# Second layer's attention units reordered so that half of the tokens finish early, with their projection, norm, routing and experts placed in the last units

## The chip, the cores and the metric

The kernel runs on all 8 cores of one Trainium2 chip, two cores to each of four batches. Each core takes all 1024 tokens of its batch through the first layer, and returns the result of one half of the tokens (512, its "own" ones). The cores do not talk to each other. The time is that of the slowest core, in microseconds of the device. A core has TensorE (PE in the rows), VectorE (DVE), ScalarE (ACT), GpSimd (POOL) and SyncE (SP, which issues the transfers here). They run side by side and are ordered by semaphores alone; each runs its own instructions strictly in the order in which they are written.

## What is computed

Two layers, each with layer norm, attention with residual, layer norm and a second block with residual. The change is in the second layer. Cut to it (x is 4 x 1024 x 128, 16 heads of 8, 8 experts of which 2 are taken for each token):

```python
h = _layernorm(x) * (1 + ca) + sa
x = x + ga * attention(h)            # 16 heads; q, k with rotation; softmax over all 1024 keys; ctx @ Wo + bo
h = _layernorm(x) * (1 + cb) + sb
logits = h @ router_w.T              # 8 experts
probs = softmax(logits)
topk_vals, topk_idx = top_k(probs, 2)
topk_w = topk_vals / (topk_vals.sum(-1) + 1e-06)
expert_out = einsum('nh,eho->eno', h, expert_weights)
out = ((combined + remap_bias) * weights).sum(axis=0)   # of the two chosen experts
x = x + gb * out
```

## The kernel before, in words

A tile is 128 tokens, so a core has 8 tiles of keys and 4 of its own queries. The second layer's attention goes in 8 units (`UNITS`). A unit is one group of four heads (`NG` = 4 groups) and one half of the own queries (two tiles, `QT`). In the kernel before, unit `u` takes the group `u // 2` and the half `u % 2`. So each half is complete only with unit 6 or 7.

The loop `for k in range(-LEAD, STEPS1)` is written out once for each engine and has 64 steps from 0 on (8 to a unit, `US`) and 11 ahead of it (`LEAD`). In step k:

- TensorE makes the scores of which maxima are taken, 11 steps ahead (`max1_item(k + 11)`, two matmuls of 512 columns), for one query tile against 512 keys of two heads at a time. VectorE reduces them (`row_max1`). The last maxima are those of step 52.
- TensorE makes the value products of step k - 1 (`pv1_items`) and then the turned scores of step k + 1 (`st1_items(2k + 2)`). ScalarE makes the exponentials of step k, two of 128 x 512 (`expd1`). TensorE waits with the value products for both exponentials of their step, and with the scores for the first exponential of step k.
- At steps 6, 14, ... (`ROWS_AT`) the maxima of a unit are turned into rows (`max1_to_rows`) and copied by ScalarE. At steps 10, 18, ..., 58 (`CTX_AT`) the finished context of a unit is transposed (`ctx_transposes`), after ScalarE's copy `o1_raw`, and VectorE divides it by the sums (`ctx_out`, into `ctx1`).

Maxima, rows and contexts share two pairs of PSUM banks, `banks[0]` and `banks[3]`, in turns (`pair_uses1`, `pair_free1`). The list `USES1` fixes who takes the next one, and TensorE waits until the use before the last has been read. In a step with a row or a context the maximum's scores come last in the step, and in the step behind it they come behind the value product.

After the loop follows one chain over all four tiles: `ctx_transposes(7)`, `ctx_out(7)`, transposes of `ctx1`, ScalarE's copy `ctxT`, the projection (`wo1_mm`), residual and statistics on VectorE, the inverse root in nine small operations (`scales`), the normalised `h` (`normal`), transposes, scale and shift on ScalarE (`hT_d`), the router (`lg_mm`), the order of the experts (`beats`, `oh1`), the weights (`coef`) and a term of the bias (`bias_tok`). TensorE runs 15 matmuls on zeros (`stay_busy(15)`) behind the projection. Then it makes the eight experts' outputs of each tile, in two matmuls of 512 columns. VectorE multiplies and adds the experts of tiles 1 and 3. ScalarE makes the products of tiles 0 and 2 (`prod`), of which GpSimd adds those of tile 0 and VectorE those of tile 2 in one long reduction. Each tile is multiplied by the gate `mod1[:, 1, :]`, added to `x_own` and sent out.

## Time and profile before

| | |
|---|---|
| runs of the kernel before | 521.96 and 522.25 us, median 522.1 |
| profiled execution: its time | 522.3 us |
| its span on the slowest core (2) | 520.5 us, TensorE's mean granted clock 0.959 |
| spans of cores 0 to 7 | 517.7, 519.1, 520.5, 518.9, 517.5, 513.4, 516.9, 517.1 us |
| busy: TensorE, VectorE, ScalarE, GpSimd | 89%, 60%, 44%, 35% |
| GpSimd in the last 100 us, in slices of 13 us | at most 2 tenths |

The profile is that of one execution, on its slowest core. Times are in us from the start of the span. The busy share of TensorE says little by itself, since matmuls overlap and their ends are modelled; the clock of TensorE that was granted is given for stretches, as a share of full speed. What comes before the second layer's attention loop ends at about 384 us and is not touched. A row of the timeline has the start, the busy time, the engine, the line, the operation, what it writes and reads, the number of instructions merged into it, and in brackets how long the engine had been idle and whom it waited for.

### The profile page before, as it was taken

The page shows a single profiled execution, that of the slowest core. Times are in us where ns is not written, and L with a number is a line of the kernel's source. Part 1 is how long each engine was busy: PE and PEld are TensorE (multiplying, and loading weights), DVE is VectorE, ACT ScalarE, POOL GpSimd, SP SyncE. Part 2 cuts the span into 40 slices and gives each one's busy share as a digit, 9 for nine tenths or more (in the row PEclk, how much of TensorE's full clock was granted, in tenths as well). Part 3 has the DMA queues.
Part 4 walks back from the last instruction along what each step waited for, and adds up shares of the span by engine and source line. Part 5 has one row for each costly group of instructions (what it writes and reads, how often), then busy time and mean ns, then how long its engine had stood idle before and what let it go on. Part 6 is the DMA issues. An engine that isn't in the chain of part 4 may idle for free.

```text
span 520.5 us, 9253 instructions; the slowest of 8 cores (513.4 to 520.5 us)
## 1 busy us (share of the span) xinstructions
PE 464.1 (89%) x3623; PEld 217.4 (42%) x3623; DVE 312.9 (60%) x648; ACT 231.3 (44%) x398; POOL 184.0 (35%) x192
## 2 busy tenths in 40 slices
PE   1889999899999999999999998998898888887784
PEld 1434443444444434443447575667432222222241
DVE  5653646746546445364471576772898888886057
ACT  2534343344443433433432221053343888888703
POOL 3034637729648388294671221211050000000002
PEclk9999999999999999999999897997986999999977
DMA  6786001001001010010101000000036000000000
GB/s 143 176 214 194 1 2 43 2 1 42 3 3 42 1 42 2 3 42 3 41 1 43 2 0 1 9 2 0 0 110 209 1 1 3 1 1 1 3 1 20
DMA packets 23763, 18.35 MB, mean 35 GB/s; under 512 B 11884, under 2 KB 19884, under 8 KB 23592
## 3 DMA queue, kind: packets, MB, share of 16 engines
q1 hardware_dynamic: 23720, 17.76, 12.8%
q8 instruction: 29, 0.48, 0.4%
q14 instruction: 14, 0.11, 0.1%
HBM read 14.82 MB, written 2.93 MB: 34 GB/s over the span
## 4 chain that ended last, share of the span: by engine, by line
PE 69%; DVE 13%; ACT 8%; issue 5%; POOL 3%; DMA 1%; SPq 0%; ACTq 0%; DVEq 0%; POOLq 0%
PE banks L686 67%; POOL room L592 3%; ACT room L1426 3%; ACT room L1236 3%; DVE part_max L1568 2%; ACT room L1288 2%; DVE pmax L1914 1%; PE banks L690 1%; DMA x<-in_x 1%; DVE room L1686 1%; DVE room L1990 1%; DVE h L1505 1%; DVE room L1457 1%; PE banks L1180 1%; DVE x_own L1457 1%
## 5 line engine op out<-in xcount | busy, mean ns | idle before, releaser
L686 PE MATMUL banks<-room 50*128 50x256 bf16 (+15 forms) x1418 | 253.6, 429 | 21.4 <-ACT room L1288 4.6
L592 POOL TENSOR_TENSOR room<-room 128x512 f32<-128x512 f32 (+5 forms) x161 | 160.4, 999 | 299.9 <-ACT room L1444 122.1
L686 PEld LDWEIGHTS banks<-room 128*64 128x64 f32 (+5 forms) x1418 | 80.9, 134 | 151.1 <-issue 68.8
L1288 ACT ACTIVATE room<-banks 128x1024 f32<-128x1024 f32 (+1 forms) x96 | 77.8, 810 | 148.1 <-PE banks L686 139.9
L1568 DVE TENSOR_REDUCE part_max<-banks 128x2 f32<-128x1024 f32 (+2 forms) x96 | 91.3, 958 | 74.7 <-PE banks L686 74.4
L1914 DVE TENSOR_REDUCE pmax<-banks 128x2 f32<-128x1024 f32 x64 | 74.9, 1220 | 5.3 <-PE banks L686 5.1
L1426 ACT ACTIVATE room<-banks 128x512 f32<-128x512 f32 x128 | 69.5, 598 | 12.3 <-PE banks L686 10.2
L1236 ACT ACTIVATE room<-banks 128x512 f32<-128x512 f32 (+3 forms) x80 | 45.8, 574 | 44.6 <-PE banks L686 37.3
L686 PE MATMUL banks<-room,v 128*9 128x256 f32 x512 | 40.5, 388 | 2.8 <-ACT room L1236 1.8
L686 PE MATMUL banks<-hT,w_qkv 128*128 128x512 f32 x64 | 32.7, 638 | 0.2 <-ACT hT L1239 0.2
L686 PE MATMUL banks<-room,ones_bf 64*128 64x512 bf16 (+1 forms) x192 | 32.0, 325 | 0.0
L686 PE MATMUL banks<-idle 128*128 128x512 bf16 x105 | 31.9, 440 | 0.0
L686 PE MATMUL banks<-masks 64*128 64x64 bf16 (+1 forms) x512 | 31.6, 203 | 0.0
L686 PEld LDWEIGHTS banks<-masks 64*128 64x128 bf16 x512 | 24.1, 94 | 17.9 <-issue 8.7
L1559 DVE CAST room<-room 128x512 bf16<-128x512 f32 x16 | 6.8, 428 | 28.1 <-ACT room L1236 28.1
L1553 DVE COPY room<-banks 128x512 f32<-128x512 f32 x16 | 11.1, 691 | 11.8 <-PE banks L686 11.8
L686 PE MATMUL banks<-w_out,room 128*128 128x128 f32 x128 | 16.9, 290 | 0.5 <-DVE room L1457 0.5
L686 PEld LDWEIGHTS banks<-idle 128*128 128x128 bf16 x105 | 11.1, 111 | 14.4 <-issue 7.4
L686 PEld LDWEIGHTS banks<-w_qkv,hT 128*128 128x128 f32 x128 | 15.0, 191 | 4.6 <-DVE room L1553 4.5
L686 PEld LDWEIGHTS banks<-hT,w_qkv 128*128 128x128 f32 x64 | 11.4, 198 | 13.0 <-issue 13.0
L686 PE MATMUL banks<-w_qkv,hT 128*128 128x128 f32 x128 | 16.7, 282 | 0.0
L686 PEld LDWEIGHTS banks<-w_out,room 128*128 128x128 f32 x128 | 15.6, 200 | 2.3 <-issue 1.3
(286 smaller groups left out, 365.1 us busy)
## 6 DMA issues: line engine op xcount, KB each, us to landing
room<-softmax_inverses SPq DMA_DIRECT2D x14, 256.0 KB, 3.9
room<-k_stack SPq DMA_DIRECT2D x3, 512.0 KB, 6.1
w_qkv<-in_L_attn_w_qkv SPq DMA_DIRECT2D x6, 224.0 KB, 5.8
k_stack<-room SPq DMA_DIRECT2D x6, 192.0 KB
mask_in<-in_attention_mask SPq DMA_DIRECT2D x1, 1024.0 KB, 7.4
rope<-rope_constants SPq DMA_DIRECT2D x1, 1024.0 KB, 10.7
room<-q_stack SPq DMA_DIRECT2D x3, 256.0 KB, 7.5
q_stack<-room SPq DMA_DIRECT2D x6, 96.0 KB
```

The lines of the kernel that those rows point to most:

```text
L592: return pool.tensor_tensor(dst, a, b_, op)
L686: return pe.matmul(dst, lhsT, rhs, start=start, stop=stop)
L690: last = pe.transpose(dst[:, t * P:(t + 1) * P], src[:, t, :], eye)
L1180: last = pe.transpose(dst[:, t * P:(t + 1) * P], o_raw[u % 2][:, t * P:(t + 1) * P], eye)
L1236: return act.activation(dst, src, ACT.Copy)
L1288: act.activation(dst, banks[1][:, :, lo:HALF], ACT.Exp, scale=SCALE0).then_inc(sem("expd"), 1)
L1426: act.activation(ring1[n % RING1], bank[ST1_BANK[n % 3]], ACT.Exp, scale=SCALE).then_inc(sem("expd1"), 1)
L1457: return dve.tensor_tensor(dst, a, b_, op)
L1553: dve.tensor_copy(kT[n % 2][:, half_cols(c)], bank[projection_bank(n, 1, c)]).then_inc(sem("k_evac"), 1)
L1559: dve.tensor_copy(q_bf[:, half_cols(c)], qT[n % 2][:, half_cols(c)]).then_inc(sem("qb_cast"), 1)
L1568: dve.reduce_max(part_max[:, :, t, c], banks[max_pair(n, m)][:, :, 0:w], AX).then_inc(sem("row_max"), 1)
L1914: dve.reduce_max(pmax1[:, :, g, QT * (u % 4) + t, c], banks[(0, 3)[USE1["max", m] % 2]][:, :, :], AX).then_inc(sem("row_max1"), 1)
```

## The change

- The units are reordered by two tables: `HEADS1` gives the group of heads and `PART1` the half of the queries. The units 0, 2, 3 and 4 are the first half, so it is complete behind unit 4's context at step 42.
- Two new uses of the pairs: at step 44 TensorE transposes the first half's context and VectorE copies it; at step 48 TensorE projects it, VectorE adds it to the residual and, behind the maximum of that step, takes the statistics. The context of unit 6 no longer uses a pair.
- When the maxima are over (step 53), VectorE normalises the first half. TensorE transposes it at step 55 and routes it at step 56; ScalarE makes the small exponential behind its work of step 56; VectorE orders and weighs the experts. TensorE makes the experts' outputs of tile 0 in four pieces of 256 columns at steps 57 to 60, those of tile 1's first four experts at step 63 and behind the loop. VectorE mixes tile 0 (`mix_tile(0)`) and adds tile 1's bias term ahead of the last context.
- Behind the loop the chain goes over two tiles. The rest of tile 1's experts come behind the second projection; ScalarE makes tile 1's products and TensorE adds them up by matmuls with the identity (`add_products`), with 4 matmuls on zeros behind them instead of 15.
- Of tiles 2 and 3, VectorE adds experts 0 to 3 straight into `x_own`; ScalarE makes the products of 4 to 7 and of the bias, TensorE adds them up, and VectorE adds the sums last.
- The gate is multiplied into the expert weights once, on GpSimd, behind the first unit's maxima. So the products by the gate at the end go, and GpSimd has no work at the end.

The core of the diff:

```diff
 ROWS_AT = {US * (u + 1) + 1: u for u in range(UNITS)}
 CTX_AT = {US * (u + 1) + 2: u for u in range(UNITS - 1)}
+HEADS1 = (0, 0, 1, 2, 3, 1, 2, 3)
+PART1 = (0, 1, 0, 0, 0, 1, 1, 1)
+PART_DONE = max(u for u in range(UNITS) if PART1[u] == 0) + 1
+CTXT_AT, OUT_AT, NORMAL_AT, ROUTE_AT = 44, 48, 55, 56
+EXPERTS_AT = {57: 0, 58: 1, 59: 2, 60: 3, 63: 4}
+HT_BANK, LG_BANK, CTX_BANK = (0, 5), (1, 2), {6: 6, 7: 5}
...
-    return slice(u % 2 * QU, u % 2 * QU + QU)
+    return slice(PART1[u] * QU, PART1[u] * QU + QU)
...
-        if k in CTX_AT:
+        if k in CTX_AT and CTX_AT[k] not in CTX_BANK:
             order.append(("ctx", CTX_AT[k]))
+        if k == CTXT_AT:
+            order.append(("ctxT", 0))
+        if k == OUT_AT:
+            order.append(("out", 0))
...
+EX_BANK = ((7, 0), (1, 6), (3, 4), (0, 6))
+EX_SUM = {1: 7, 2: 1, 3: 5}
...
+            pool.wait_ge(sem("row_max1"), US)
+            tt(experts[:, :, :], experts[:, :, :], mod1[:, 1, :].unsqueeze(1).to_broadcast([P, E, D]), ALU.mult).then_inc(sem("x_own"), 1)
...
-                elif m % (2 * US) == 0:
-                    pe.wait_ge(sem(f"stack{u // 2}"), 32)
+                elif m % US == 0 and HEADS1.index(HEADS1[u]) == u:
+                    pe.wait_ge(sem(f"stack{HEADS1[u]}"), 32)
```

```diff
             for k in range(-LEAD, STEPS1):
-                row_or_ctx = k + LEAD in ROWS_AT or k in CTX_AT
-                behind = k + LEAD - 1 in ROWS_AT or k - 1 in CTX_AT
+                row_or_ctx = k + LEAD in ROWS_AT or k in CTX_AT or k in (CTXT_AT, OUT_AT)
+                behind = k + LEAD - 1 in ROWS_AT or k - 1 in CTX_AT or k - 1 in (CTXT_AT, OUT_AT)
                 if not row_or_ctx and not behind:
                     next_max(k)
                 if k + LEAD == 1:
@@ -1196,6 +1243,15 @@
                     stay_busy(1 if k + LEAD < 6 else 2, bank[5])
                 if k > 0:
                     pv1_items(k - 1)
+                if k == NORMAL_AT:
+                    pe.wait_ge(sem("ln_d"), QT)
+                    pe.wait_ge(sem("row_max1"), STEPS1)
+                    part_transposes(bank[HT_BANK[0]], h, 0).then_inc(sem("lnd_mm"), 1)
+                if k == ROUTE_AT:
+                    route_part(bank[LG_BANK[0]], 0)
+                    pe.wait_ge(sem("x_own"), 2)
+                if k in EXPERTS_AT:
+                    two_experts(EXPERTS_AT[k])
...
-                    ctx_transposes(CTX_AT[k], pair_free1("ctx", CTX_AT[k])[:, 0, :])
+                    u = CTX_AT[k]
+                    ctx_transposes(u, bank[CTX_BANK[u]] if u in CTX_BANK else pair_free1("ctx", u)[:, 0, :])
+                if k == CTXT_AT:
+                    dst = pair_free1("ctxT", 0)
+                    pe.wait_ge(sem("ctx1"), PART_DONE)
+                    part_transposes(dst[:, 0, :], ctx1, 0).then_inc(sem("ctxT_mm"), 1)
+                if k == OUT_AT:
+                    out_part(pair_free1("out", 0)[:, 0, :], 0)
...
+            two_experts(5)
+            ctx_transposes(UNITS - 1, bank[CTX_BANK[UNITS - 1]])
...
+            part_transposes(bank[2], ctx1, 1).then_inc(sem("ctxT_mm"), 1)
+            out_part(bank[3], 1)
+            half_experts(1, 1)
+            pe.wait_ge(sem("end_dve"), 1)
+            add_products(1, E)
+            stay_busy(4, bank[2])
             pe.wait_ge(sem("ln_d"), TH)
...
+            part_transposes(bank[HT_BANK[1]], h, 1).then_inc(sem("lnd_mm"), 1)
+            route_part(bank[LG_BANK[1]], 1)
+            for t in range(QT, TH):
                 for a in range(2):
-                    last = mm(bank[END_BANKS[t][a]], hT[:, t * P:(t + 1) * P], experts[:, 4 * a:4 * a + 4, :].rearrange("p e d -> p (e d)"))
-                last.then_inc(sem("ex_mm"), 1)
+                    half_experts(t, a)
+            for t in range(QT, TH):
+                add_products(t, GH + 1)
```

```diff
+                if k == ROUTE_AT:
+                    route_exp(0)
...
+            act.wait_ge(sem("ctxT_mm"), 2)
+            copy(ctxT[:, QU:], bank[2][:, 0:QU]).then_inc(sem("ctxT"), 1)
+            act.wait_ge(sem("coef"), 1)
+            products(1, range(E))
+            act.wait_ge(sem("lnd_mm"), 2)
+            act.activation(hT[:, QU:2 * QU], bank[HT_BANK[1]][:, 0:QU], ACT.Identity, bias=mod_col[:, 1, 3:4], scale=mod_col[:, 1, 4:5]).then_inc(sem("hT_d"), 1)
+            route_exp(1)
+            act.wait_ge(sem("coef"), 3)
+            for t in range(QT, TH):
+                products(t, range(GH, E))
+                act.wait_ge(sem("coef"), 4)
+                act.activation(prod[:, t % 2, GH, :], mod1[:, 1, :], ACT.Copy, scale=bias_tok[:, t:t + 1]).then_inc(sem("prod"), 1)
```

```diff
+            def mix_tile(t):
+
+                dve.wait_ge(sem("ex_mm"), 2 * t + 1)
+                bias_to(t)
+                for e in range(0, E, 2):
+                    if e == GH:
+                        dve.wait_ge(sem("ex_mm"), 2 * t + 2)
+                    add_to(moe, t, e + 1, first=e == 0)
+                    add_to(x_own, t, e)
+                dve.wait_ge(sem("moe_sum"), sums[0])
+                tt(x_own[:, t, :], x_own[:, t, :], moe[:, t, :], ALU.add).then_inc(sem("end_dve"), 1)
...
+                if k == CTXT_AT:
+                    dve.wait_ge(sem("ctxT_mm"), 1)
+                    dve.tensor_copy(ctxT[:, 0:QU], banks[(0, 3)[USE1["ctxT", 0] % 2]][:, 0, 0:QU]).then_inc(sem("ctxT"), 1)
+                if k == OUT_AT:
+                    dve.wait_ge(sem("x_own"), 1)
+                    residual_part(0, banks[(0, 3)[USE1["out", 0] % 2]][:, 0, :])
...
+                if k == OUT_AT:
+                    statistics(x_own, range(QT))
+                if k == STEPS1 - LEAD:
+                    normal_part(0)
+                    dve.wait_ge(sem("lnd_mm"), 1)
+                    dve.tensor_scalar(hT[:, 0:QU], bank[HT_BANK[0]][:, 0:QU], mod_col[:, 1, 4:5], mod_col[:, 1, 3:4], ALU.mult, ALU.add).then_inc(sem("hT_d"), 1)
```

```diff
+                    order_experts(0, bank[LG_BANK[0]])
+                    weigh_experts(0)
             dve.wait_ge(sem("coef"), 2)
-
-            for e in range(E):
-                for t in END_ON_DVE:
-                    src = bank[END_BANKS[t][e // 4]][:, (e % 4) * D:(e % 4 + 1) * D]
-                    if e == 0:
-                        dve.wait_ge(sem("ex_mm"), EX_ORDER.index(t) + 1)
-                        dve.tensor_scalar(moe[:, t, :], src, coef[:, t, 0:1], bias_tok[:, t:t + 1], ALU.mult, ALU.add).then_inc(sem("moe_sum"), 1)
-                    else:
-                        dve.wait_ge(sem("moe_sum"), 2 * e - 1 + END_ON_DVE.index(t))
-                        dve.scalar_tensor_tensor(moe[:, t, :], src, coef[:, t, e:e + 1], moe[:, t, :], ALU.mult, ALU.add).then_inc(sem("moe_sum"), 1)
-
-            def finish(t):
-                link(tt(moe[:, t, :], moe[:, t, :], mod1[:, 1, :], ALU.mult))
-                tt(x_own[:, t, :], x_own[:, t, :], moe[:, t, :], ALU.add).then_inc(sem("end_dve"), 1)
-
-            dve.wait_ge(sem("moe_sum"), 2 * E)
-            for t in END_ON_DVE:
-                finish(t)
-
-            dve.wait_ge(sem("prod"), 2)
-            link(dve.reduce_sum(moe[:, END_ON_ACT[1], :], prod[:, 1, :, :].rearrange("p e d -> p d e"), AX))
-            finish(END_ON_ACT[1])
+            mix_tile(0)
+            bias_to(1)
+            ctx_out(UNITS - 1, bank[CTX_BANK[UNITS - 1]])
+
+            residual_part(1, bank[3])
+            statistics(x_own, range(QT, TH))
+            normal_part(1)
+            order_experts(1, bank[LG_BANK[1]])
+            weigh_experts(1)
+            dve.wait_ge(sem("coef"), 4)
+            dve.wait_ge(sem("ex_mm"), 2 * QT + 1)
+            for e in range(GH):
+                for t in range(QT, TH):
+                    if (e, t) == (0, QT + 1):
+                        dve.wait_ge(sem("ex_mm"), 2 * QT + 3)
```

What it moves on the engines is seen at three places. Rows are the instructions in the order written, merged where they repeat. Line numbers of the kernel before and of the changed one differ: L1914 and L1984 are the same reduction, L1457 and L1527 the same two-input operation, L686 and L691 the same matmul call, L690 and L1194 the same transposes, L1180 and L1189 those of a context.

First VectorE, from the context of unit 4 (step 42) to that of unit 5 (step 50), before:

```order
L1931 RECIPROCAL den<-banks 128x8 [waits ctx_raw]
L1457 TENSOR_TENSOR ctx<-banks,den 128x2x32 [waits dve_chain]
L1914 TENSOR_REDUCE pmax<-banks 128x2 [waits s1_mm,ctx1]
L1914 TENSOR_REDUCE pmax<-banks 128x2 [waits s1_mm] x2
L1923 TENSOR_REDUCE nmax<-pmax 128x4x2 [waits mrow1_mm,row_max1]
L1924 CAST nmax_hl<-nmax 128x4x2 [waits dve_chain]
L1457 TENSOR_TENSOR nmax_hl<-nmax,nmax_hl 128x4x2 [waits dve_chain]
L1914 TENSOR_REDUCE pmax<-banks 128x2 [waits s1_mm] x5
L1931 RECIPROCAL den<-banks 128x8 [waits ctx_raw]
```

and in the changed kernel, from the second maximum behind the context of unit 4 on to the last maximum ahead of that of unit 5:

```order
L2095 COPY room<-banks 128x256 [waits ctxT_mm]
L1984 TENSOR_REDUCE pmax<-banks 128x2 [waits s1_mm]
L1993 TENSOR_REDUCE nmax<-pmax 128x4x2 [waits mrow1_mm,row_max1]
L1994 CAST nmax_hl<-nmax 128x4x2 [waits dve_chain]
L1527 TENSOR_TENSOR nmax_hl<-nmax,nmax_hl 128x4x2 [waits dve_chain]
L1984 TENSOR_REDUCE pmax<-banks 128x2 [waits s1_mm] x3
L1527 TENSOR_TENSOR x_own<-x_own,banks 128x256 [waits wo1_mm,x_own]
L1984 TENSOR_REDUCE pmax<-banks 128x2 [waits s1_mm,x_c]
L1563 BN_STATS stats<-x_own 128x6 x2
L1566 BN_AGGR mv<-stats 128x2 [waits dve_chain]
L1566 BN_AGGR mv<-stats 128x2
L1984 TENSOR_REDUCE pmax<-banks 128x2 [waits s1_mm,dve_chain]
```

Among the same maxima there are now a copy of 128 x 256, an add of 128 x 256, and two pairs of statistics instructions; the copy and the add wait for TensorE.

Next TensorE, from the value product of step 54 on, through steps 55 to 57, before (9 x 256 is a value product, 128 x 256 turned scores):

```order
L686 MATMUL banks<-room,v 9x256 [waits expd1]
L686 MATMUL banks<-room,v 9x256 x3
L686 MATMUL banks<-room 128x256 [waits expd1,mrow1]
L686 MATMUL banks<-room 128x256 x3
L686 MATMUL banks<-room,v 9x256 [waits expd1]
L686 MATMUL banks<-room,v 9x256 x3
L686 MATMUL banks<-room 128x256 [waits expd1]
L686 MATMUL banks<-room 128x256 x3
L686 MATMUL banks<-room,v 9x256 [waits o1_raw,expd1]
L686 MATMUL banks<-room,v 9x256 x3
L686 MATMUL banks<-room 128x256 [waits expd1]
L686 MATMUL banks<-room 128x256 x3
```

and in the changed kernel:

```order
L691 MATMUL banks<-room,v 9x256 [waits expd1]
L691 MATMUL banks<-room,v 9x256 x3
L1194 MATMUL banks<-consts,h 128x128 [waits row_max1,ln_d]
L1194 MATMUL banks<-consts,h 128x128
L691 MATMUL banks<-room 128x256 [waits expd1,mrow1]
L691 MATMUL banks<-room 128x256 x3
L691 MATMUL banks<-room,v 9x256 [waits expd1]
L691 MATMUL banks<-room,v 9x256 x3
L691 MATMUL banks<-router,hT 128x8 [waits hT_d]
L691 MATMUL banks<-router,hT 128x8
L691 MATMUL banks<-room 128x256 [waits expd1,x_own]
L691 MATMUL banks<-room 128x256 x3
```

Two transposes, which wait for the normalised tiles (`ln_d`), stand ahead of the last unit's first scores, and the router's two matmuls stand behind the next value product.

Last TensorE behind the last context, before:

```order
L690 MATMUL banks<-consts,ctx 128x128 [waits ctx1]
L690 MATMUL banks<-consts,ctx 128x128 x3
L686 MATMUL banks<-attn_w,room 128x128 [waits ctxT]
L686 MATMUL banks<-attn_w,room 128x128 x3
L686 MATMUL banks<-idle 128x512 x15
L690 MATMUL banks<-consts,h 128x128 [waits ln_d]
L690 MATMUL banks<-consts,h 128x128 x3
L686 MATMUL banks<-router,hT 128x8 [waits hT_d]
L686 MATMUL banks<-router,hT 128x8 x3
L686 MATMUL banks<-experts,hT 128x512 x6
L686 MATMUL banks<-experts,hT 128x512 [waits lg_sub]
L686 MATMUL banks<-experts,hT 128x512
```

and in the changed kernel:

```order
L691 MATMUL banks<-attn_w,room 128x128 [waits ctxT]
L691 MATMUL banks<-attn_w,room 128x128
L691 MATMUL banks<-experts,hT 128x512
L691 MATMUL banks<-room,consts 128x128 [waits prod,end_dve]
L691 MATMUL banks<-room,consts 128x128 [waits prod] x7
L691 MATMUL banks<-idle 128x512 x4
L1194 MATMUL banks<-consts,h 128x128 [waits ln_d]
L1194 MATMUL banks<-consts,h 128x128
L691 MATMUL banks<-router,hT 128x8 [waits hT_d]
L691 MATMUL banks<-router,hT 128x8
L691 MATMUL banks<-experts,hT 128x512 x4
L691 MATMUL banks<-room,consts 128x128 [waits prod] x10
```

The chain is on two tiles instead of four; an expert product, eight sums and four matmuls on zeros stand where fifteen on zeros stood, and four expert products of 512 columns and ten sums follow the router in the place of eight expert products.

## Rows read from the trace of the kernel before

**Rows 1.** Timeline of VectorE, core 2, one unit of the loop with maxima.

```profile
437.94 0.21 DVE L1931 RECIPROCAL den<-banks 128x8 f32<-128x8 f32 x1 [1.14 <-PE banks L1180]
...
444.17 4.62 DVE L1914 TENSOR_REDUCE pmax<-banks 128x2 f32<-128x1024 f32 x4 [0.49 <-PE banks L686]
449.89 0.21 DVE L1931 RECIPROCAL den<-banks 128x8 f32<-128x8 f32 x1 [1.10 <-PE banks L1180]
```

**Rows 2.** Timeline, the last eleven steps, which have no maxima.

```profile
478.34 0.18 DVE L1457 TENSOR_TENSOR nmax_hl<-nmax,nmax_hl 128x8 bf16<-128x8 f32 x1
...
481.45 0.40 PE L686 MATMUL banks<-room 50*128 50x256 bf16 x4 [1.59 <-ACT room L1426]
...
485.69 0.62 PE L686 MATMUL banks<-room,v 128*9 128x256 f32 x8
...
486.25 0.39 PE L686 MATMUL banks<-room 50*128 50x256 bf16 x4
...
486.57 0.62 PE L686 MATMUL banks<-room,v 128*9 128x256 f32 x8
486.67 4.32 ACT L1426 ACTIVATE room<-banks 128x512 f32<-128x512 f32 x8 [0.16 <-PE banks L686]
...
491.04 0.62 PE L686 MATMUL banks<-room,v 128*9 128x256 f32 x8 [0.46 <-ACT room L1426]
```

**Rows 3.** Timeline, the closing chain behind the loop.

```profile
493.23 0.66 PE L690 MATMUL banks<-consts,ctx 128*128 128x128 f32 x4 [0.63 <-DVE ctx L1457]
...
494.58 2.01 PE L686 MATMUL banks<-attn_w,room 128*128 128x128 f32 x8 [0.69 <-ACT room L1236]
...
496.68 0.69 DVE L1457 TENSOR_TENSOR x_own<-x_own,banks 128x512 f32<-128x512 f32 x1 [3.50 <-PE banks L686]
...
498.72 0.17 DVE L1500 TENSOR_SCALAR nvar<-mv 128x4 f32<-128x4 f32 x1
...
500.50 1.12 DVE L1505 TENSOR_SCALAR h<-x_own,mv,rstd 128x128 f32<-128x128 f32 x4
...
501.68 0.66 PE L690 MATMUL banks<-consts,h 128*128 128x128 f32 x4 [1.04 <-DVE h L1505]
...
503.20 1.06 PE L686 MATMUL banks<-router,hT 128*128 128x8 f32 x8 [0.87 <-ACT hT L1239]
...
504.30 0.19 DVE L1959 TENSOR_REDUCE m<-banks 128x4 f32<-128x32 f32 x1 [2.68 <-PE banks L686]
...
506.12 0.19 DVE L1969 TENSOR_REDUCE m<-lg 128x4 f32<-128x32 f32 x1
...
507.81 0.41 DVE L1987 TENSOR_SCALAR room<-banks,coef,bias_tok 128x128 f32<-128x128 f32 x1
...
509.86 3.70 DVE L1990 SCALAR_TENSOR_TENSOR room<-banks,coef,room 128x128 f32<-128x128 f32 x14
...
511.66 1.90 ACT L1444 ACTIVATE room<-banks,coef 128x128 f32<-128x128 f32 x7
...
518.25 0.29 DVE L1457 TENSOR_TENSOR x_own<-x_own,room 128x128 f32<-128x128 f32 x1
```

**Rows 4.** Timeline: prices; last row a window's busy times, third number from the end PEclk.

```profile
308.83 0.41 DVE L1584 COPY room<-banks 128x256 f32<-128x256 f32 x1
...
510.19 0.19 PEld L686 LDWEIGHTS banks<-experts,hT 128*128 128x128 f32 x1 [0.24 <-issue]
...
510.62 0.19 PEld L686 LDWEIGHTS banks<-experts,hT 128*128 128x128 f32 x1 [0.24 <-issue]
...
505.00:506.00 1.00, 1.00 (x2) 0.34 (x1) 0.93 (x3) 0.00 (x0) 0.00 (x0) 0.50 0.00 0
```

**Rows 5.** Timeline: first maxima, last load's issue; then the page's loads (median to landing).

```profile
384.37 9.24 DVE L1914 TENSOR_REDUCE pmax<-banks 128x2 f32<-128x1024 f32 x8
...
395.68 0.47 SPq L571 DMA_DIRECT2D room<-q_stack  x1
...
room<-q_stack SPq DMA_DIRECT2D x3, 256.0 KB, 7.5
```

201 lines of the change are left out of this document (117 added, 84 removed).

## The prediction

> **What bounds the kernel now.** I read the spans by core first, then the last 80 us of core 2 (the slowest, 520.5 us in the table above) in order of time, VectorE's rows before TensorE's. The change touches only the second layer's attention loop and what follows, so three stretches count.
>
> The first is the loop while maxima are still taken (steps up to 52). The reader is to see in [rows 1] that VectorE sets the pace. A unit repeats every 11.95 us (437.94 to 449.89). In it VectorE reduces eight times, each some 1.16 us (4.62 us for four, the idle time ahead of them in brackets), works on the small maxima and the context, and is idle only twice: 0.49 us behind the row of maxima and 1.10 us ahead of the context. Both idle pieces stand where something other than a maximum uses one of the two PSUM pairs that TensorE and VectorE hand to each other. TensorE cannot run ahead there, as each maximum waits until the use before the last of the pairs is read.
>
> The second is the last eleven steps, which have no maxima. VectorE has ended its last small reduction at 478.5 and then waits for the context of step 58 [rows 2]. ScalarE sets the pace: eight exponentials in 4.32 us, two to a step, so 1.08 us a step. TensorE needs 0.56 us from a value product's start to the next scores' start and 0.32 us from there to the next value product, 0.88 us a step when it waits for nothing, so 0.20 us of slack. The last value product ends at 491.66 (491.04 + 0.62).
>
> The third is the closing chain, one engine after another [rows 3]. From 491.66 to 507.81 it goes through context, transposes, projection, residual, statistics, scales, normalising, transposes, router, order and weights. From 507.81 the eight experts of four tiles are mixed; the last add ends at 518.54 (518.25 + 0.29) and the output transfer ends the span 2.0 us later.
>
> **The change, part by part.**
>
> *Order of units.* Units 3 to 6 take other heads or halves, with the same shapes and counts. Group 2 is now wanted at maximum 24 instead of 32, group 3 at 32 instead of 48. The last load of the groups is issued at 395.68, and its kind lands 7.5 us behind its issue (median), near 404; VectorE's first maximum is at 384.37, and 24 of 1.16 us end at 412 at the earliest [rows 5]. So the order costs nothing; if a load were late, it would cost only by what it passes 412.
>
> *Two new uses of the pairs, at steps 44 and 48.* At 44 TensorE transposes two context tiles and VectorE copies them; at 48 TensorE projects two tiles and VectorE adds them to the residual and, behind one more maximum, takes two tiles' statistics. VectorE's own work is a 128x256 copy of 0.41 us [rows 4] and gap, 0.44; an add of the same size, 0.45; and statistics at most 0.8 (the whole stretch of residual and statistics for four tiles is 2.04 us, 496.68 to 498.72 [rows 3]). That is 1.7. Each use may also cost the bubble of 1.10 us that the context has [rows 1]: 3.9 in all. It may cost less than the work: the next context comes two steps after 48, and its bubble of 1.10 can swallow the statistics, which leaves 0.9. Since TensorE issues the maximum behind the product in the steps that follow such a use, it arrives there somewhat late, but it also needs less than two full steps to come back. I take the work and one bubble, **+2.8** (0.9 to 3.9).
>
> *Insertions in the last eleven steps.* VectorE runs the normalising chain of two tiles from 478.5: scales 1.78 (498.72 to 500.50) and two of four tiles of the 1.18 us that follow, 0.6 [rows 3]. That ends at 480.9. TensorE's transposes of two tiles (0.66 for four [rows 3], so 0.44 at most) then end by 481.4, and the scores of the last unit start at 481.45 now, having waited 1.59 us for ScalarE [rows 2]; so step 55 hides them. If that cover were gone they would cost 0.4. At step 56 the router's product delays the scores and, more, ScalarE's small exponential waits for VectorE's subtraction: two exponentials last 1.08, while value product, router (half of 1.10) and two small VectorE operations need about 1.6, then the exponential itself; 0.7 in all. Behind it in ScalarE's queue stand all later exponentials, so this shifts the rest. At step 57 the delay hides the first expert product. An expert product of 512 columns is two instructions, spaced 0.43 us at full clock (510.19, 510.62) [rows 4], so it lasts 0.86, and one of 256 columns half of that, 0.43; at half clock each lasts twice as long. At 58, 59, 60 and 63 it exceeds the slack of 0.20 by 0.23 each, 0.9. The sixth stands behind the last value product, beside ScalarE's copy of it. **+1.6**, with ends 0.9 (insertions of 3.1 less eleven slacks of 0.20) and 3.4 (all of them and the stall in full).
>
> *The closing chain on two tiles.* Halved where it goes by tiles, with a fixed part where small: transposes and copy 1.35 (493.23 to 494.58) to 0.9; projection 2.10 to 1.0; residual and statistics 2.04 to 1.2; normalising 1.18 to 0.6; transposes and shift 1.52 to 0.95; router 1.10 to 0.6; order 1.82 (504.30 to 506.12) to 1.4. Scales 1.78 and weights 1.69 stay [rows 3]. Sum **-4.4**. What was before it must be done: VectorE's mixing of tile 0 (weights from about 484.5 on, a late context, then ten operations of 0.27) ends near 491, the context of the last unit comes near 494.
>
> *The mixing.* Before, 507.81 to 518.54, 10.73 us. After, VectorE has eight adds of 0.264 (fourteen in 3.70 us), 2.1; ScalarE has ten products of 0.27 (seven in 1.90) from 0.3 ahead, done at +2.7 [rows 3]; TensorE adds each as it comes, and one sum, one VectorE add and their handovers are 0.75. So +3.5, if the expert products are there: four of 0.86 at full clock end 3.4 us behind the router, and the coefficients come 3.1 us behind it. **-7.2**. The long reduction over eight products and the products by the gate go. The gate is multiplied into the expert weights on GpSimd, which has no other work from there on and some 50 steps until the first expert product, so at nothing; without that cover the multiply would cost its own time once.
>
> *The clock.* From 505 to 506 TensorE ran at a granted 0.50, its level of 1.2 GHz [rows 4]. What it had done before was thin: it waited 0.63 to 1.04 us at several handovers [rows 3]. At that level four expert products last 6.9 us instead of 3.4, and the end comes 2.5 later. Where the fifteen fillers stood there are now one expert product, eight sums and four fillers; at half clock those end about 1.3 behind the normalised tiles. Ends 0 and +3.8; I take **+1.5**, since the slowest core was one that had the half clock in the closing chain.
>
> The Trainium skill, "TensorE: Matmul & The Clock Gate", section "HAM oscillation — how this bites in real kernels", says that waits between bursts of matmuls throttle the array, so that each burst starts cold. This speaks against four fillers in the place of fifteen; by it the clock term is its upper end, and the time the second rival's.
>
> Sum: 520.5 + 2.8 + 1.6 - 4.4 - 7.2 + 1.5 = 514.8. The profiled execution took 522.3, 1.8 above its span, and is 0.2 above the median of the runs, 522.1. So 514.8 + 1.8 - 0.2 = **516.4 us**.
>
> **The rivals.**
>
> 1. *The two new uses bring no bubble.* For it: VectorE never idles for three reductions behind a context, so TensorE has come back by then [rows 1]. Against: the bubble of 1.10 us stands in each unit. Then the middle costs 0.9 to 1.7 instead of 2.8: 514.9. If the clock also stays full, 513.4.
> 2. *Half clock through the whole closing chain.* For it the 0.50 of [rows 4]; against it, sums and one product now fill part of the time. The clock term is 3.8: 518.7.
> 3. *Slower: half clock already in the last eleven steps.* At half clock a step of TensorE is 2 x 0.88 = 1.76 against ScalarE's 1.08, 0.68 more in each of eight steps, 5.4, and five expert products cost another 0.43 each, 2.2: 7.6 in all, 524.0. It decides against the change (more than 522.1) from about six of those eight steps on. Against it: TensorE is busier there than before, and its pace before was that of full clock [rows 2].
> 4. *The first half is not done in time*, so that the early work stands ahead of the last context on VectorE. The margin is 3 us by the working above; each us beyond it costs one. If it were late by 6 us: 516.4 + 3 = 519.4.
>
> **How the numbers follow.** My forecast 0.50, rival 1 0.22, rival 2 0.20, rival 3 0.04, rival 4 0.04. The range 513.0 to 520.3 takes in the first, second and fourth and half of the bounds' width at either end. A measurement of this kernel can tell about 2% from no change, 10.4 us: below 511.7 only if all terms go to their low ends and one more is missing, 0.05; above 532.5 nothing here reaches, 0.02; within, 0.93.
>
> **What would show it.** In the profile after: VectorE's reductions end near 481.3 instead of 478 (two more idle pieces of about 0.5 to 1.1 us, ahead of a copy and of an add of 128x256); the last value product ends near 496; from there to the first of the last eight adds about 11.8 us instead of 16.15; from there to the last add about 3.5 to 5 instead of 10.73; granted clock 0.50 in part of the last 12 us. It is wrong if the last unit's scores wait for the normalised tiles, if ScalarE idles over 1 us a step between 57 and 61, or if the last sums wait for the expert products by more than 2.5 us.

## The result and the profile after

| | before | changed |
|---|---|---|
| median | 521.79 us (16 runs) | 519.46 us (17 runs) |
| ratio | | 0.9958, 95% interval 0.9939 to 0.9978 |
| span of the profiled execution's slowest core | 520.5 (core 2) | 517.1 (core 1) |

In some executions some cores are granted a lower clock over a long time and take longer; the medians of this table include these executions, while the ratios, and the times and stretches further down, leave such executions or cores out.

The time fell by 2.3 us; the forecast was 5.7. By the measure of 2% this is no change, as forecast, and 519.46 lies in the range. Two stretches cost over 2 us more than forecast, so I split the span of the two slowest cores at six marks: VectorE's first reduction of the layer, the fifth and the sixth context (RECIPROCAL), the end of the last value product, the end of the weights, and the last add.

| stretch | before, core 2 | changed, core 1 | difference | forecast |
|---|---|---|---|---|
| up to the first reduction | 384.37 | 385.28 | +0.9 | 0 |
| to the fifth context | 77.57 | 79.67 | +2.1 | 0 |
| to the sixth context | 11.96 | 13.56 | +1.6 | +2.8 |
| to the end of the last value product | 17.76 | 21.65 | +3.9 | +1.6 |
| to the start of the mixing | 16.15 | 11.63 | -4.5 | -4.4 |
| to the last add | 10.73 | 3.27 | -7.5 | -7.2 and +1.5 |
| to the span's end | 1.99 | 2.03 | 0.0 | 0 |

They add up to the 3.4 us by which the spans differ. The 0.9 us of the first row are no work of the change: the first reduction starts anywhere from 380.8 to 385.0 us on the eight cores before, and from 380.9 to 385.3 after. The two closing stretches came out as forecast or shorter. The rest of this text is about the second and the fourth row. The second is larger on most cores than on the slowest: the same stretch is 75.5 to 77.6 us over the eight cores before and 79.0 to 79.7 after.

The timeline of VectorE at the end of the first unit's maxima, before, core 2:

```profile
393.85 0.18 DVE L1924 CAST nmax_hl<-nmax 128x8 bf16<-128x8 f32 x1
```

and in the changed kernel, core 1:

```profile
394.80 0.17 DVE L1993 TENSOR_REDUCE nmax<-pmax 128x8 f32<-128x16 f32 x1
395.00 2.22 DVE L1994 CAST nmax_hl<-nmax 128x8 bf16<-128x8 f32 x1
397.25 0.18 DVE L1527 TENSOR_TENSOR nmax_hl<-nmax,nmax_hl 128x8 bf16<-128x8 f32 x1
```

and the timeline of GpSimd there:

```profile
394.85 2.34 POOL L605 TENSOR_TENSOR experts<-experts,mod 128x1024 f32<-128x1024 f32 x1 [2.40 <-DVE pmax L1984]
```

The CAST of 128x8 elements is 2.22 us long and ends with GpSimd's multiply of the experts by the gate (397.22 against 397.19). The same CAST of the next unit, beside nothing, is 0.18 us long (407.39 on core 4), as the first one was before the change. Everything of the first unit hangs on it: the rows, ScalarE's copy, the first scores.

The middle in the changed kernel, VectorE on core 1, between the two contexts (before: [rows 1] without the copy and the add):

```profile
464.95 0.21 DVE L2001 RECIPROCAL den<-banks 128x8 f32<-128x8 f32 x1 [1.10 <-PE banks L1189]
...
467.81 0.42 DVE L2095 COPY room<-banks 128x256 f32<-128x256 f32 x1
...
474.98 0.42 DVE L1527 TENSOR_TENSOR x_own<-x_own,banks 128x256 f32<-128x256 f32 x1 [0.85 <-PE banks L691]
475.44 1.23 DVE L1984 TENSOR_REDUCE pmax<-banks 128x2 f32<-128x1024 f32 x1
476.58 0.47 DVE L1563 BATCH_NORM_STATS2 stats<-x_own 128x6 f32<-128x128 f32 x2
477.09 0.25 DVE L1566 BATCH_NORM_AGGREGATE mv<-stats 128x2 f32<-128x6 f32 x2
477.37 1.23 DVE L1984 TENSOR_REDUCE pmax<-banks 128x2 f32<-128x1024 f32 x1
478.51 0.20 DVE L2001 RECIPROCAL den<-banks 128x8 f32<-128x8 f32 x1
```

The copy has no bubble ahead of it, the add one of 0.85, and the sixth context none: its 1.10 has been filled with the statistics. The busy times of 0.42, 0.42 and 0.72 and the 0.85, less the 1.10, are 1.3; the other 0.3 is most likely lost between the reductions: one that follows another directly adds 1.16 us, one that stands alone is 1.23 long.

TensorE in the last eleven steps, core 1 (before: [rows 2]):

```profile
485.61 0.44 PE L1194 MATMUL banks<-consts,h 128*128 128x128 f32 x2 [0.99 <-DVE h L1575]
486.21 0.40 PE L691 MATMUL banks<-room 50*128 50x256 bf16 x4 [0.16 <-ACT room L1489]
486.61 0.62 PE L691 MATMUL banks<-room,v 128*9 128x256 f32 x8
487.15 0.61 PE L691 MATMUL banks<-router,hT 128*128 128x8 f32 x4
487.70 0.39 PE L691 MATMUL banks<-room 50*128 50x256 bf16 x4
488.13 1.02 PE L691 MATMUL banks<-room,v 128*9 128x256 f32 x8
489.07 1.22 PE L691 MATMUL banks<-experts,hT 128*128 128x256 f32 x2
490.23 0.61 PE L691 MATMUL banks<-room 50*128 50x256 bf16 x4
```

The same value product is 0.62 us long at 486.61 and 1.02 us at 488.13; the first expert pair takes 1.22 and a later one 0.70. The windows of core 1 (the number before the last two of a row is the granted clock) say why:

```profile
486.00:488.00 2.00, 1.84 (x21) 0.90 (x20) 0.72 (x2) 1.91 (x5) 0.00 (x0) 1.00 0.00 0
488.00:490.00 2.00, 1.96 (x12) 0.65 (x10) 1.75 (x10) 1.19 (x3) 0.00 (x0) 0.55 0.00 0
490.00:492.00 2.00, 2.00 (x14) 0.55 (x14) 0.67 (x7) 1.09 (x2) 0.00 (x0) 0.59 0.00 0
492.00:494.00 2.00, 2.00 (x18) 0.74 (x17) 0.58 (x3) 1.09 (x2) 0.00 (x0) 1.00 0.00 0
```

TensorE had idled for 0.99 us behind the normalised tiles; then it ran at 1.2 GHz. Seven of eight cores show this (stretch 21.5 to 22.9 us), one, core 0, does not, and has 20.12. Before the change TensorE idled 1.59 us at this place and the clock stayed at 1.00 on all cores.

The end on core 1, VectorE (before: the last rows of [rows 3]):

```profile
511.59 0.16 DVE L1527 TENSOR_TENSOR bias_tok<-m 128x2 f32<-128x2 f32 x1
511.79 2.16 DVE L2064 SCALAR_TENSOR_TENSOR x_own<-banks,coef,x_own 128x128 f32<-128x128 f32 x8
513.86 0.47 DVE L1527 TENSOR_TENSOR x_own<-x_own,banks 128x128 f32<-128x128 f32 x2
514.77 0.29 DVE L1527 TENSOR_TENSOR x_own<-x_own,banks 128x128 f32<-128x128 f32 x1 [0.43 <-PE banks L691]
```

### The profile page after: what moved, and what is told of

Its sections match the earlier page's. It is cut to its first block, busy times and chain, and to the rows that moved or that the text cites. A ratio compares the mean times of both kernels' runs of the same rounds, so it can differ in the third digit from the quotient of the medians.

```text
span 517.1 us, 9354 instructions; the slowest of 8 cores (513.4 to 517.1 us)
## 1 busy us (share of the span) xinstructions
PE 466.8 (90%) x3654; PEld 220.3 (43%) x3654; DVE 316.4 (61%) x675; ACT 231.6 (45%) x401; POOL 182.8 (35%) x188
## 3 DMA queue, kind: packets, MB, share of 16 engines
q1 hardware_dynamic: 23720, 17.76, 12.8%
## 4 chain that ended last, share of the span: by engine, by line
PE 63%; DVE 13%; POOL 9%; ACT 7%; issue 6%; DMA 1%; SPq 0%; ACTq 0%; POOLq 0%; DVEq 0%
PE banks L691 62%; POOL room L605 9%; DVE pmax L1984 3%; ACT room L1489 3%; ACT room L1295 2%; DVE part_max L1638 2%; ACT room L1347 2%; DMA x<-in_x 1%; DVE room L1756 1%; PE banks L695 1%; DVE h L1575 1%; PE banks L1189 1%; DVE room L1527 0%; DVE stats L1563 0%; DVE nmax_hl L1994 0%
## 5 line engine op out<-in xcount | busy, mean ns | idle before, releaser
L691 PE MATMUL banks<-room 50*128 50x256 bf16 (+15 forms) x1418 | 255.5, 432 | 20.5 <-DVE pmax L1984 4.9
L605 POOL TENSOR_TENSOR room<-room 128x512 f32<-128x512 f32 (+5 forms) x158 | 157.8, 1001 | 178.3 <-PE banks L691 113.6
L691 PEld LDWEIGHTS banks<-room 128*64 128x64 f32 (+5 forms) x1418 | 81.4, 135 | 150.6 <-issue 71.9
L1347 ACT ACTIVATE room<-banks 128x1024 f32<-128x1024 f32 (+1 forms) x96 | 77.8, 811 | 148.1 <-PE banks L691 139.7
L1984 DVE TENSOR_REDUCE pmax<-banks 128x2 f32<-128x1024 f32 x64 | 75.3, 1220 | 5.6 <-PE banks L691 5.1
L691 PE MATMUL banks<-room,v 128*9 128x256 f32 x512 | 41.5, 397 | 1.6 <-ACT room L1295 1.1
L691 PE MATMUL banks<-hT,w_qkv 128*128 128x512 f32 x64 | 32.5, 634 | 0.2 <-ACT hT L1298 0.2
L691 PE MATMUL banks<-room,ones_bf 64*128 64x512 bf16 (+1 forms) x192 | 32.0, 325 | 0.0
L691 PEld LDWEIGHTS banks<-masks 64*128 64x128 bf16 x512 | 24.1, 94 | 17.9 <-issue 8.7
L691 PE MATMUL banks<-masks 64*128 64x64 bf16 (+1 forms) x512 | 31.6, 203 | 0.0
L691 PE MATMUL banks<-idle 128*128 128x512 bf16 x94 | 28.3, 432 | 0.0
L1623 DVE COPY room<-banks 128x512 f32<-128x512 f32 x16 | 11.1, 691 | 11.6 <-PE banks L691 11.6
L691 PE MATMUL banks<-w_out,room 128*128 128x128 f32 x128 | 16.9, 290 | 0.5 <-DVE room L1527 0.5
L691 PEld LDWEIGHTS banks<-w_qkv,hT 128*128 128x128 f32 x128 | 15.0, 191 | 4.6 <-DVE room L1623 4.5
L691 PEld LDWEIGHTS banks<-hT,w_qkv 128*128 128x128 f32 x64 | 11.4, 198 | 12.8 <-issue 12.8
L691 PE MATMUL banks<-w_qkv,hT 128*128 128x128 f32 x128 | 16.7, 282 | 0.0
L691 PEld LDWEIGHTS banks<-w_out,room 128*128 128x128 f32 x128 | 15.6, 200 | 2.3 <-issue 1.3
L691 PEld LDWEIGHTS banks<-room,v 128*9 128x9 f32 x512 | 7.8, 88 | 18.7 <-ACT room L1489 12.6
```

The costliest lines, as they stand in the source:

```text
L605: return pool.tensor_tensor(dst, a, b_, op)
L691: return pe.matmul(dst, lhsT, rhs, start=start, stop=stop)
L1347: act.activation(dst, banks[1][:, :, lo:HALF], ACT.Exp, scale=SCALE0).then_inc(sem("expd"), 1)
L1623: dve.tensor_copy(kT[n % 2][:, half_cols(c)], bank[projection_bank(n, 1, c)]).then_inc(sem("k_evac"), 1)
L1984: dve.reduce_max(pmax1[:, :, g, QT * (u % 4) + t, c], banks[(0, 3)[USE1["max", m] % 2]][:, :, :], AX).then_inc(sem("row_max1"), 1)
```

## The experiments

The theory after the traces: (1) GpSimd's gate multiply blocks VectorE's CAST, which costs 2 us and more at the head of the loop; (2) the idle 0.99 us and what follows it bring TensorE's clock down in the last steps, 1.3 to 2.8 us; (3) what is left there, 2.35 us, is the insertions at full clock. The rival for (1) is that the new order of units or its loads cost the 3 us, for (2) that the low clock is hidden behind ScalarE.

**The multiply one maximum later.**

```diff
-            pool.wait_ge(sem("row_max1"), US)
+            pool.wait_ge(sem("row_max1"), US + 1)
```

> One edit on the changed kernel: GpSimd's multiply of the experts by the gate (2.34 us) starts one maximum later in the second layer, beside VectorE's reductions over score banks and no longer beside the conversion of the first unit's maxima (CAST nmax_hl<-nmax, which took 2.22 us in the changed kernel and 0.18 before). Theory A (the multiply holds VectorE's short operations on SBUF up, and the first scores come late): the CAST is back at about 0.2 us, the stretch from the first reduction of the layer to the fifth context goes from 79.0-79.7 back to 75.5-77.6 us, the time falls by some 2.8 us to about 516.7. Theory B (the new order of the units, or the loads ahead of the loop, makes the 3 us): CAST or not, the stretch stays at 79 and the time at 519.5. Theory C (the reductions over banks are held up in the same way): the next reduction of 1.1 us becomes one of 2 to 3 us and the time stays within 1 us of 519.5.

Core 4, timelines of VectorE and GpSimd:

```profile
388.02 0.18 DVE L1994 CAST nmax_hl<-nmax 128x8 bf16<-128x8 f32 x1
...
390.02 2.36 DVE L1984 TENSOR_REDUCE pmax<-banks 128x2 f32<-128x1024 f32 x2 [0.49 <-PE banks L691]
```

```profile
389.61 2.35 POOL L605 TENSOR_TENSOR experts<-experts,mod 128x1024 f32<-128x1024 f32 x1 [3.84 <-DVE pmax L1984]
```

The CAST is back at 0.18. The multiply, still 2.35 us long, now lies beside reductions over banks, which keep their 1.18 us (2.36 for two). The stretch to the fifth context is 75.5, 75.5, 77.3 and 77.6 us on cores 4, 3, 2 and 5, as before the change. The two executions that count took 515.0 and 517.1 us, but the ratio, 0.9887, has an interval of 0.9733 to 1.0042 and settles nothing by itself. Theory A by the stretches; B and C fall.

**The kernel before with such a multiply.**

```diff
+            pool.wait_ge(sem("row_max1"), US)
+            tt(experts[:, :, :], experts[:, :, :], ones[:, 0:D].unsqueeze(1).to_broadcast([P, E, D]), ALU.mult).then_inc(sem("x_own"), 1)
...
+            pe.wait_ge(sem("x_own"), 2)
```

> The kernel before with one thing added: a GpSimd multiply of the experts by ones, of the same shape (128x1024) and at the same point as in the changed kernel; the result is unchanged. Theory A (the multiply beside VectorE's conversion costs the 3 us by itself, whatever the order of the units): the CAST of the first maxima goes from 0.18 to about 2.2 us, the stretch to the fifth context from 75.5-77.6 to about 79 us, the time from 521.8 to about 524.5. Theory B (it is the new order or the loads): the time stays at 521.8 within 0.7 us. A value between, 1 to 2 us up, would say that the multiply is a part of it and TensorE's clock after the wait the other.

Core 3, VectorE and then GpSimd:

```profile
391.61 2.22 DVE L1926 CAST nmax_hl<-nmax 128x8 bf16<-128x8 f32 x1
```

```profile
391.44 2.34 POOL L592 TENSOR_TENSOR experts<-experts,ones 128x1024 f32<-128x1024 f32 x1 [2.09 <-DVE pmax L1916]
```

The old order of units, the same 2.22 us. The stretch is 79.1 to 79.9 us on cores 2 to 7, all of which had 75.5 to 77.6 without the multiply. The times are unclear (1.0106, interval 0.9894 to 1.0318). With the run above this closes (1) from both sides: the multiply alone does it, and the new order costs nothing.

**The multiply in two halves.**

```diff
-            pool.wait_ge(sem("row_max1"), US)
-            tt(experts[:, :, :], experts[:, :, :], mod1[:, 1, :].unsqueeze(1).to_broadcast([P, E, D]), ALU.mult).then_inc(sem("x_own"), 1)
+            for e0, count in ((0, US), (GH, US + 1)):
+                pool.wait_ge(sem("row_max1"), count)
+                tt(experts[:, e0:e0 + GH, :], experts[:, e0:e0 + GH, :], mod1[:, 1, :].unsqueeze(1).to_broadcast([P, GH, D]), ALU.mult).then_inc(sem("x_own"), 1)
...
-                    pe.wait_ge(sem("x_own"), 2)
+                    pe.wait_ge(sem("x_own"), 3)
```

> The changed kernel with GpSimd's multiply of the experts by the gate cut in two: four experts where the whole stood, four one maximum later. The whole took 2.34 us and the conversion of the maxima beside it 2.22 us. Theory A (a short operation of VectorE on SBUF waits until GpSimd's instruction that is running has ended): the CAST takes 1.0 to 1.2 us, the length of the first half, and the stretch from the first reduction to the fifth context is about 1.1 to 1.5 us shorter than 79.1 to 79.8. Theory B (it is slowed in proportion or for another reason of its own, such as its data): the CAST stays at 2.2 us. Theory C (the second half, beside the reductions over banks, holds these up): the reduction beside it takes 2 us and more in place of 1.1 to 1.2.

Core 3, VectorE and then GpSimd:

```profile
394.73 1.14 DVE L1995 CAST nmax_hl<-nmax 128x8 bf16<-128x8 f32 x1
```

```profile
394.57 1.26 POOL L605 TENSOR_TENSOR experts<-experts,mod 128x512 f32<-128x512 f32 x1 [2.89 <-DVE pmax L1985]
397.29 1.26 POOL L605 TENSOR_TENSOR experts<-experts,mod 128x512 f32<-128x512 f32 x1 [1.45 <-DVE pmax L1985]
```

The CAST lasts as long as the GpSimd instruction that is running: it ends 0.04 us behind it here and 0.03 on core 1 above. So it is blocked, not slowed. The stretch did not follow as simply: 77.25 us on core 3 and 79.06 on core 2. They differ in the granted clock behind the rows, which fell to 0.50 on core 2 and held on core 3. So the loss seems to have two parts, which the next run separates.

The Trainium skill, "SBUF — State Buffer", section "Who interferes with whom", has this rule: VectorE in a mode that uses both of its ports, which a cast can be, and GpSimd share a pair of ports, and "Whoever issues first gets the shared pair for the whole instruction; the other **fully blocks**". It also says that a reduction never contends. The traces agree with both: the CAST at 2.22 and 1.14 us, the reductions beside a whole multiply at 1.18. In which mode this CAST ran, no trace shows.

**Fillers ahead of the rows, the multiply left where it is.**

```diff
             def max1_to_rows(u):
+                if u == 0:
+                    stay_busy(6, bank[5])
                 pe.wait_ge(sem("nmax_hl"), u + 1)
```

> The changed kernel, its gate multiply where it stands, with six filler matmuls on TensorE ahead of its wait for the first unit's maxima, where it is idle for 1.36 us behind the conversion of 2.22 us. This splits the 3 us of the first stretch. Theory A (about 2 us are the late maxima, the rest the granted clock of 0.50 that follows the idle time for some six us on the cores with 79.1 to 79.8 us): the CAST stays at 2.2 us, the granted clock stays at 1.00 behind the rows, the stretch falls to 77.2 to 78 us. Theory B (all of it is the clock): it falls to 75.5 to 76.2. Theory C (all of it is the late maxima): it stays at 79.1 to 79.8 with the clock at 1.00.

Windows of core 4, then of core 0:

```profile
396.00:398.00 2.00, 1.26 (x14) 0.51 (x12) 1.88 (x2) 1.30 (x3) 0.00 (x0) 1.00 0.95 286
398.00:400.00 2.00, 1.68 (x23) 0.44 (x21) 2.00 (x3) 1.50 (x4) 0.00 (x0) 1.00 1.06 393
...
396.00:398.00 2.00, 1.73 (x12) 0.59 (x16) 2.00 (x3) 1.53 (x4) 0.00 (x0) 0.50 1.03 307
398.00:400.00 2.00, 2.00 (x18) 0.42 (x14) 1.61 (x3) 0.87 (x3) 0.00 (x0) 0.50 0.23 82
```

On cores 1 and 4, where the clock held, the stretch is 77.9 and 77.8 us. On the other six the clock fell all the same, and the stretch is 78.8 to 79.7. Before the change the cores whose clock held there had 75.5 to 76.2. So the late maxima alone cost 1.7 to 2.3 us, and the low clock behind the wait up to 1.9 more. Theory A for those two cores. On the others the fillers did not do their work: behind the rows TensorE waits again, 0.73 us for a reduction of VectorE and 0.20 for ScalarE's copy of the rows, and on some, as on core 0 (0.92), it still waits ahead of them too. Time 517.17 us, ratio 0.9923 (0.9893 to 0.9953).

**Fillers ahead of the wait for the normalised tiles.**

```diff
                 if k == NORMAL_AT:
+                    pe.wait_ge(sem("row_max1"), STEPS1)
+                    stay_busy(5, bank[1])
                     pe.wait_ge(sem("ln_d"), QT)
-                    pe.wait_ge(sem("row_max1"), STEPS1)
```

> The changed kernel with filler matmuls ahead of TensorE's wait for the normed first half (step 55), where TensorE is idle for 0.99 us and behind which the granted clock is 0.50 to 0.59 for some 3.6 us on 7 of 8 cores. Theory A (the idle stretch and the narrow transposes and router matmuls behind it bring the clock down, and that costs the last steps 1.3 us and more): with the fillers the granted clock stays at 1.00 there, the stretch from the sixth context to the last value product goes from 21.5 us on most cores to the 20.1 of the one core that kept its clock, the time falls by 1 to 1.4 us to about 518.3. Theory B (the low clock is hidden behind VectorE's and ScalarE's chain of the units): the clock is 1.00 but the stretch and the time stay within 0.4 us. Theory C (the fillers themselves push the unit's work back): the stretch grows by up to 0.5 us.

TensorE, core 1, and a window behind it:

```profile
483.26 1.25 PE L691 MATMUL banks<-idle 128*128 128x512 bf16 x5
484.36 0.40 PE L1194 MATMUL banks<-consts,h 128*128 128x128 f32 x2
...
486.85 0.62 PE L691 MATMUL banks<-room,v 128*9 128x256 f32 x8
487.39 0.70 PE L691 MATMUL banks<-experts,hT 128*128 128x256 f32 x2
```

```profile
486.00:488.00 2.00, 1.96 (x18) 0.95 (x18) 1.31 (x7) 1.76 (x5) 0.00 (x0) 1.00 0.00 0
```

The stretch from the sixth context to the last value product is 20.11 to 20.13 us on all eight cores. Ratio 0.9899 (0.9859 to 0.9938), the executions 515.6 to 517.5 us. Theory A: the low clock was not hidden and the fillers cost nothing. By the ratios the gain on the changed kernel is 3.1 us, more than the 1 to 1.4 expected, but the interval reaches down to 1.0.

Without the fillers the clock held on some cores as well, with the same rows and the same idle 0.99: on core 0 of the changed kernel, and in the run with the later multiply on cores 2 and 5 (20.12 us). With them it held on every core, here and in every later run that has them.

**The norm's transposes and what follows a step later.**

```diff
-CTXT_AT, OUT_AT, NORMAL_AT, ROUTE_AT = 44, 48, 55, 56
-EXPERTS_AT = {57: 0, 58: 1, 59: 2, 60: 3, 63: 4}
+CTXT_AT, OUT_AT, NORMAL_AT, ROUTE_AT = 44, 48, 56, 57
+EXPERTS_AT = {58: 0, 59: 1, 60: 2, 61: 3, 63: 4}
```

> The changed kernel with the norm's transposes, the router and the first four expert steps of the first half each one step later (steps 56, 57 and 58 to 61 and 63). Theory A (TensorE's idle 0.99 us at step 55 is the wait for the norm, which VectorE ends at 485.6; one step is about 2 us, so the wait is gone): no idle time there, the granted clock stays 1.00, the stretch from the sixth context to the last value product goes from 21.5 to about 20 us, the time falls by 1 to 1.5 us. Theory B (each inserted piece costs its own length wherever it stands, and the idle time only moves to another wait): the stretch stays at 21 to 21.7 and the time within 0.4 us; what would speak for it is an idle stretch of about 1 us before the next unit's maxima instead.

TensorE, core 0, and a window:

```profile
479.16 0.40 PE L691 MATMUL banks<-room 50*128 50x256 bf16 x4 [1.59 <-ACT room L1489]
...
481.08 1.04 PE L691 MATMUL banks<-room,v 128*9 128x256 f32 x8
482.05 1.02 PE L691 MATMUL banks<-router,hT 128*128 128x8 f32 x4
```

```profile
482.00:484.00 2.00, 2.00 (x20) 1.19 (x16) 0.79 (x4) 0.63 (x3) 0.00 (x0) 0.50 0.00 0
```

Both theories fall: the stretch is 23.15 to 23.4 us on every core, worse than 21.5. Only one execution gave a time that counts, 519.37 us, and the changed kernel spreads from 517.3 to 521.3, so the time shows nothing. The wait for the norm is gone, but the wait of 1.59 us for ScalarE, which was there before the change too, stands again unbroken, and the clock falls earlier and on all cores. The transposes at step 55 had cut that wait in two. Before the change the clock stayed at 1.00 behind the same wait on all eight cores, so the insertions seem to be at fault. But the kernel before with a GpSimd multiply (above), which has no insertions, shows the same fall on two cores. TensorE on its core 4, and a window:

```profile
480.70 0.39 PE L687 MATMUL banks<-room 50*128 50x256 bf16 x4 [1.60 <-ACT room L1428]
481.09 1.04 PE L687 MATMUL banks<-room,v 128*9 128x256 f32 x8
```

```profile
482.00:484.00 2.00, 1.96 (x20) 0.42 (x16) 0.00 (x0) 1.66 (x4) 0.00 (x0) 0.50 0.00 0
```

Its stretch is 18.5 us on cores 4 and 5 and 17.8 on the other six. So the insertions are not needed for the fall. What decides on which core it comes, the runs don't settle.

**The four expert pairs of steps 57 to 60 twice** (on the kernel with the later multiply and the fillers of step 55).

```diff
-            def two_experts(n):
+            def two_experts(n, count=True):
...
-                if quarter % 2:
+                if quarter % 2 and count:
...
+                    if EXPERTS_AT[k] < 4:
+                        two_experts(EXPERTS_AT[k], False)
                     two_experts(EXPERTS_AT[k])
```

> The kernel with both edits, and each of the four expert products of steps 57 to 60 (0.70 us, granted clock 1.00) issued twice, which leaves the result as it is. It sizes the term for the insertions, which was forecast at 1.6 us and came out at 2.35 at full clock. Theory A (in these steps TensorE sets the pitch: 1.50 us a step with a pair against 1.08 of ScalarE's exponentials): the stretch from the sixth context to the last value product grows by four further pairs, 2.2 to 2.8 us, from 20.12 to about 22.6. Theory B (ScalarE's exponentials set the pitch and most of a pair is hidden; the 2.35 us are the norm's transposes and the router): it grows by under 1 us.

ScalarE, core 4:

```profile
479.39 1.09 ACT L1492 ACTIVATE room<-banks 128x512 f32<-128x512 f32 x2 [0.76 <-PE banks L691]
481.33 1.09 ACT L1492 ACTIVATE room<-banks 128x512 f32<-128x512 f32 x2 [0.85 <-PE banks L691]
```

The stretch is 21.83 to 21.86 us, +1.7 for four pairs of two matmuls, 0.43 each: that is what two matmuls of 256 columns add to TensorE's queue (1.13 for four against 0.70 for two). It lies between the two forecasts and nearer A: ScalarE waits for TensorE in every step that holds pairs.

**Two pairs moved back** (same base): the one of step 63 to behind the last value product, and the one that stood there to behind the transposes of the last context. Both are of tile 1, the second tile; the expectation calls it the third.

```diff
-EXPERTS_AT = {57: 0, 58: 1, 59: 2, 60: 3, 63: 4}
+EXPERTS_AT = {57: 0, 58: 1, 59: 2, 60: 3}
...
-            two_experts(5)
+            two_experts(4)
             ctx_transposes(UNITS - 1, bank[CTX_BANK[UNITS - 1]])
+            two_experts(5)
```

> As the run with both edits, and two of the third tile's expert products moved out of the last steps: one from step 63 to behind the last value product, one to behind the transposes of the last context, where TensorE waits 0.56 us for VectorE's division. Theory A (in the last steps TensorE is the bound at full clock, so that each inserted pair of 0.70 us costs about 0.6 there, and 0.1 or nothing in a wait of the closing chain): the stretch from the sixth context to the last value product falls from 20.1 to about 19.5 us, that from there to the mixing stays at 11.6 or grows by 0.1, the time is 0.4 to 0.6 us under that of the run with both edits. Theory B (ScalarE's exponentials of 1.08 us a step are the bound and the pair is hidden): the first stretch stays at 20.1 and the second, which now holds one product in the wait, grows by up to 0.2: no gain.

On cores 4 and 5 the stretch is 20.02 us instead of 20.12 and the next one is unchanged at 11.64. Theory B: the pair of step 63 had cost 0.1 where it stood, since TensorE has caught up by then; without the pair it waits 0.46 us for ScalarE ahead of the last value product. So a pair costs 0.43 in a row of steps that all hold one, and almost nothing in this lone step. The run gave no time that counts.

**Both edits together.** The later multiply and the fillers of step 55; run twice. Of the first run only cores 0 and 1 count (75.5, 13.56, 20.12, 11.64 us), of the second all.

> The changed kernel with both edits that took effect alone: GpSimd's multiply one maximum later (it brought the stretch to the fifth context back from 79.1-79.8 to 75.5-77.6 us) and the filler matmuls ahead of the wait for the first half's norm (they brought the stretch from the sixth context to the last value product from 21.5 to 20.1 us). Theory A (the two losses lie one behind the other on the path): both stretches as short as in their own runs, the time 3 + 1.4 us under the changed kernel's 519.5, so about 515.1, and 0.987 of the kernel before. Theory B (a time saved in the first stretch is lost again, since the phase of the clock differs on every core): one of the stretches is long again, the time 516.5 or more.

> The kernel with both edits once more, since the chip of its first run held nearly all its executions at a low clock. As there: 3 + 1.4 us under the changed kernel, so 0.987 of the kernel before, if both losses lie on the path one behind the other; 0.991 or more, if one of them is lost again.

513.22 us (513.04 to 513.46), ratio 0.9852, interval 0.9828 to 0.9876. That is 8.1 us under the kernel before (521.33 in these runs) and by the ratios 5.5 us under the changed one. The stretches are 75.5 to 77.6, 13.56, 20.12, 11.64 and 3.27 us on all cores. Theory A. The expected 0.987 lies within the interval.

**Four more fillers ahead of the first scores** (on both edits), in the wait for ScalarE's copy of the rows.

```diff
+                if n == 0:
+                    stay_busy(4, bank[5])
                 if n % UI == 0:
                     pe.wait_ge(sem("mrow1"), 2 * (u + 1))
```

> The kernel with both edits and four filler matmuls ahead of TensorE's wait for the first row of maxima, where it is idle for 0.7 to 1.0 us in the kernel with both edits (513.2 us). There the granted clock falls to 0.50 for some three us on cores 1, 2, 3, 5 and 6, whose stretch to the fifth context is 76.9 to 77.6 us against 75.5 to 76.2 on the others. Theory A (the idle time brings it down): the clock holds at 1.00 on all cores, the stretch is 75.5 to 76.3 on every core, the time 512.3 to 512.9. Theory B (the fillers, at half clock on some cores, run past the end of the wait and push the first scores back): the stretch grows by 0.2 to 0.5 and the time stays within 0.4 us of 513.2.

The stretch is 76.1 to 76.2 us on cores 0 to 4 and 76.8 on core 5, in place of 75.5 to 77.6: the cores with the longest stretch gain and those with the shortest lose 0.6. The clock behind the rows held at 1.00 on every core. Each theory has a part. The best execution took 512.28 us, the ratio is 0.9839 with an interval of 0.9769 to 0.9909; against 0.9852 that is no difference that can be told.

## Why the prediction was right and wrong, by its steps

- *Order of units: at nothing.* Right. With the later multiply the first stretch is what it was before.
- *The gate multiplied on GpSimd, "which has no other work from there on", so at nothing.* **This is the step that failed.** I looked for what else GpSimd had to do and for who waits for the product, not for what VectorE does beside it. It cost 2.1 us on the slowest core, which had had a low clock there before too, and 2.8 to 4.2 on those that had kept theirs: 1.7 to 2.3 of late maxima, the rest low clock behind them. The row on which the look should have fallen is the CAST of 0.18 us, whose successor is the first row of maxima.
- *Two new uses: +2.8.* Too high; 1.6 was measured. The work was right, the full bubble was not: 0.85 ahead of the add and none at the copy, and the sixth context's bubble took the statistics. That was the first rival, with its 0.9 to 1.7.
- *Insertions: +1.6.* Mis-sized; 3.9 on the slowest core. 2.35 of it stand at full clock: ScalarE's waits in this stretch sum to 3.03 us (0.23, 0.33, 0.42, 0.79, 0.42 and 0.84 on core 1 of the kernel with fillers) against 0.90 before (0.16 and 0.74 on core 4), and its small exponential of 0.22 adds some 0.1 to the difference. I had given each pair 0.43 less a slack of 0.20; ScalarE's pitch rose by 0.42 a step, so a step with a pair had no slack left, and the pairs issued twice cost their full 0.43 each. The transposes were hidden, as forecast: the idle 0.99, their 0.44 and the 0.16 left ahead of the scores are the old wait of 1.59. The other 1.3 to 2.8 (1.5 on the slowest core) are the half clock of seven cores. It is the third rival, with 1.3 to 2.8 of its 7.6 us, and it came although TensorE had more to do than before, which I had put against it.
- *Closing chain -4.4:* right, -4.5. *Mixing -7.2:* right, -7.5, though against core 2 only, whose clock was half in part of it; on the five cores that had 9.5 us there before, the gain is 6.2. *Its clock +1.5:* did not come; the granted clock was 1.00 from 501 to 516 on core 1, with four fillers. The second rival falls. The Trainium skill's rule on bursts and waits, cited in the prediction ("TensorE: Matmul & The Clock Gate", section "HAM oscillation — how this bites in real kernels"), fits the falls behind the waits of the last steps (0.99 us) and at the head of the loop (0.97 to 2.23 us); in the closing chain the clock held at 1.00 behind waits of 0.30 to 0.66 us, and before the change behind one of 1.59 us.
- *The sum:* that 519.46 lies in the range is in part luck. The gate and the insertions missed by 4.4 us together, and 3.0 came back by the two new uses (1.2) and by the mixing with its clock (1.8), for reasons that have nothing to do with the losses.
- *First half done in time:* right. On core 4 tile 1's bias term ends at 495.97 and the last context's division comes at 499.57.
- *Signs named:* the last small reduction came at 483 instead of 481.3, the last value product's end at 500.2 instead of 496. These two showed the loss; 11.6 and 3.27 us behind it were near what was named. Of the signs of being wrong one came: ScalarE idled for 1.46 us once on core 1 (ahead of 490.87, at half clock). The half clock named for the last 12 us did not come.

## What to carry to other kernels

Before work is moved to an idle GpSimd, look at what VectorE does beside it: here a 2.3 us GpSimd instruction over SBUF turned a 0.18 us CAST on the critical chain into 2.22, and the cure was to start it one step later, beside reductions that read PSUM. Where a change puts new waits or narrow matmuls into a stretch that is bound elsewhere, look at the granted clock behind the wait on every core, and fill the wait; five fillers there gave back 1.4 us and more. A gain of twelve us at the end that shows as two is best found by cutting the span at marks that both traces have.

## What was not expected of the hardware

- VectorE's CAST of 128x8 from SBUF to SBUF ends 0.03 to 0.04 us behind the GpSimd instruction that was running when it was due (2.22 us beside 2.34, 1.14 beside 1.26), while a reduction over banks beside the same multiply kept its 1.18 us.
- TensorE's granted clock fell to 0.50 in steps in which TensorE was busy nearly throughout, some 2.6 us behind an idle 0.99 (core 1: idle up to 485.61, clock 0.55 over 488 to 490). With the same rows it fell on some cores and not on others, and an idle 1.59 at the same place had no such sequel on any core before the change and had it on two of eight in the run with the added multiply. Moving three pieces of work one step later made it fall on all cores instead of seven.
